# Attention 1 in turned form: scores with the keys down the partitions, denominators spread by an fp32 product, reciprocals of 448 columns on VectorE

## The chip, the cores and the metric

The kernel runs on one core of a Trainium2 chip. The metric is the device time of one execution in microseconds (us), the lower the better. A core has five engines that run side by side, each through a queue of its own in order: TensorE (PE: matrix products, with the loads of their weights shown as PEld), VectorE (DVE), ScalarE (ACT), GpSimd (POOL) and SyncE (SP, which here issues transfers). They wait for each other on semaphores only. TensorE writes into PSUM, eight banks of 512 fp32 columns; VectorE and ScalarE read PSUM, POOL does not.

## The reference

The reference is four layers of cross attention and a feed-forward part, each added to `x` of shape (32, 56, 128), with one context of shape (32, 1500, 96). The change touches the second attention only ("attention 1", tiles `a1m_...`), which computes, of a normalised `x`:

```python
HEADS, DIM_HEAD, SCALE = 16, 64, 64 ** (-0.5)
q = (x @ Wq).reshape(B, N, HEADS, DIM_HEAD).transpose(0, 2, 1, 3)
k = (context @ Wk).reshape(B, M, HEADS, DIM_HEAD).transpose(0, 2, 1, 3)
v = (context @ Wv).reshape(B, M, HEADS, DIM_HEAD).transpose(0, 2, 1, 3)
attn = jax.nn.softmax(jnp.einsum('bhnd,bhmd->bhnm', q, k) * SCALE, axis=-1)
out = jnp.einsum('bhnm,bhmd->bhnd', attn, v)
out = out.transpose(0, 2, 1, 3).reshape(B, N, HEADS * DIM_HEAD) @ Wo + bo
```

Here B = 32 sequences, N = 56 queries each and M = 1500 keys.

## The kernel before

Attention 1 is `attend_heads`, one stage of a program whose stages follow one another. The weights are folded beforehand: `a_w` holds for each head Wq times Wk, so that a query becomes a row of 96 numbers that meets the context itself, and `vo` holds Wv times Wo. A sequence thus has 16 x 56 = 896 rows of queries (`width`), 1500 keys and 96 channels; two sequences form a pair, and there are 16 pairs.

Products run in fp32r, a rounded fp32 format. To keep fp32 accuracy a factor is split into a rounded part and its remainder ("high" and "low"), and a product is the sum of three: high by high, and twice high by low. Queries are split by VectorE (`qhi`, `qlo`), keys and values by POOL (`cxt`, `cn`; lines 1074 and 1077).

The work goes in units of 128 query rows, seven to a sequence, 14 to a pair (`nu`). For a unit TensorE makes the scores, rows down the partitions, in three PSUM banks of 500 keys (`scores`, line 1147, nine products). VectorE takes each bank's maximum (line 1229) and the negated maximum of the three (1232). ScalarE takes the exponential with that as bias and adds up the rows (1279). VectorE adds the three sums and takes the reciprocal, one number for a row (1251, 1253). POOL multiplies the probabilities by it (1099). TensorE transposes them, twelve blocks of 125 keys (`turn`, 1160). ScalarE copies the result rounded (`high_part`, 1290), and VectorE writes the remainder (`low_part`, 1241: one operand in PSUM, one in SBUF). TensorE sums the values over the keys for two or three units at once, 36 products of 256 or 384 columns (`sums`, 1180). ScalarE evacuates the sums into `on_t` (1300); once a pair the output product follows (`project`, 1190) and a copy with the bias (1304). Four times a pair, TensorE makes a quarter of the next pair's queries (`queries`, 1130), which VectorE splits.

The order is written out by hand: `rounds` walks through the units, and each engine's `step` names what it does in unit `u`. The transposes lag by one unit, the remainders by two, the sums by a table (`pieces`).

Of the kernel before, what the change touches and what calls it, by code (L numbers as in the profile page):

```python
# [25 lines left out]
F32 = mybir.dt.float32  # L26
# [948 lines left out]
def attend_heads(nc, g, name, ctx_d, ctx_t, ob, a_w, vo):  # L975
# [17 lines left out]
    with ExitStack() as ctx:
        st = Stage(nc, ctx, name + "m")
        cxt = st.sb("cxt", [C, 2, 2, S], F32R)
        raw, cn = st.sb("raw", [NK, KT * C]), st.sb("cn", [NK, 2, 2, KT * C], F32R)
# [19 lines left out]
        def rounds(eng, step):  # L1016

            for u in range(nu):
                step(0, u, 0)
            for i in range(1, NP):  # L1020
                for u in range(nu):
                    step(i, u, i % 2)
# [1840 lines left out]
```

## Time and profile before

| what | value |
|---|---|
| median of 3 runs | 4450.69 us (4438.69 to 4451.91) |
| profiled execution, its own time | 4448.94 us |
| its span | 4447.2 us |
| TensorE busy | 3863.2 us (87%) |
| VectorE busy | 3315.1 us (75%) |
| ScalarE busy | 2488.7 us (56%) |
| POOL busy | 2077.4 us (47%) |

The profile shows one execution. A busy share is an average over stages that are limited by different things, so a stage is read by itself: windows of its time, the timeline of an engine, and groups of its instructions. Matmul records overlap, since the engine is pipelined: the distance between two starts is what one costs in a full queue, and the duration of a record includes the time until its result has landed. An operation "x32" in a timeline is 32 instructions in a row.

### The profile page before, as it was taken

How to read it: one execution, taken by the hardware profiler on the slowest of the kernel's cores; microseconds unless marked ns; L12 is line 12 of the kernel's file. 1: busy time of each engine (PE TensorE's matmuls, PEld its weight loads, DVE VectorE, ACT ScalarE, POOL GpSimd, SP SyncE). 2: the span in 40 equal slices, each digit the busy share in tenths (PEclk: the TensorE clock that was granted, in tenths of full speed). 3: DMA queues.
4: the chain of work that ended last, by engine and by line, in shares of the span. 5: the costliest groups of instructions: out<-in, count | busy, mean ns of one | idle time of the engine just before them, and what ended most of it. 6: DMA issues, size and time to landing. Idle time of an engine off the chain costs nothing. (4 is left out here: it accounts for less than half of the span.)

```text
span 4447.2 us, 83400 instructions
## 1 busy us (share of the span) xinstructions
PE 3863.2 (87%) x30821; PEld 3216.6 (72%) x30821; DVE 3315.1 (75%) x6324; ACT 2488.7 (56%) x5601; POOL 2077.4 (47%) x2160
## 2 busy tenths in 40 slices
PE   6799999985799999999999867778699999985883
PEld 5577777764799999999999855556477777764752
DVE  1688888866577777777777688898688888875656
ACT  4366666652466666666666556666366666663431
POOL 0223222221577777777777566677223222322500
PEclk7799999996899999999999988899699999996996
DMA  9454554530101001000010100000345445534092
GB/s 342 109 115 105 116 120 106 112 82 8 31 22 32 27 27 32 27 27 27 27 32 27 27 22 20 20 1 1 90 112 121 112 106 121 118 70 113 1 205 55
DMA packets 102313, 318.67 MB, mean 72 GB/s; under 512 B 35494, under 2 KB 44376, under 8 KB 101912
## 3 DMA queue, kind: packets, MB, share of 16 engines
q1 hardware_dynamic: 98328, 294.91, 28.1%
q10 hardware_dynamic: 3584, 18.43, 1.1%
q8 instruction: 249, 4.08, 0.4%
q14 instruction: 152, 1.25, 0.1%
HBM read 146.27 MB, written 19.54 MB: 37 GB/s over the span
## 5 line engine op out<-in xcount | busy, mean ns | idle before, releaser
L1099 POOL TENSOR_TENSOR a1m_prob<-a1m_prob,a1m_den 128x500 f32<-128x500 f32 x672 | 666.2, 1018 | 303.5 <-DVE a1m_den L1253 303.5
L1279 ACT ACTIVATE a1m_prob<-a1m_ps_s,a1m_neg_max 128x500 f32<-128x500 f32 x672 | 446.9, 674 | 486.1 <-DVE a1m_neg_max L1232 486.1
L1229 DVE TENSOR_REDUCE a1m_bank_max<-a1m_ps_s 128x1 f32<-128x500 f32 x672 | 451.9, 678 | 231.6 <-PE a1m_ps_s L1147 231.2
L809 DVE TENSOR_REDUCE a2m_bank_max<-a2m_ps_s 112x1 f32<-112x500 f32 x768 | 481.3, 669 | 86.0 <-PE a2m_ps_s L679 83.7
L809 DVE TENSOR_REDUCE a0m_bank_max<-a0m_ps_s 112x1 f32<-112x500 f32 x768 | 481.6, 669 | 85.3 <-PE a0m_ps_s L679 82.1
L1180 PE MATMUL a1m_ps_o<-a1m_prob_t,a1m_cn 125*96 125x256 f32 (+1 forms) x3456 | 502.8, 299 | 0.4 <-DVE a1m_prob_t L1241 0.4
L1180 PEld LDWEIGHTS a1m_ps_o<-a1m_prob_t,a1m_cn 125*96 125x96 f32 x3456 | 467.5, 161 | 33.2 <-issue 0.6
L1147 PE MATMUL a1m_ps_s<-a1m_cxt,a1m_qhi 96*128 96x500 f32 x1344 | 435.0, 405 | 3.2 <-ACT a1m_prob L1279 1.8
L910 ACT ACTIVATE a0m_prob_t<-a0m_ring 125x448 f32<-125x448 f32 x768 | 382.1, 548 | 94.7 <-PE a0m_ring L633 93.5
L910 ACT ACTIVATE a2m_prob_t<-a2m_ring 125x448 f32<-125x448 f32 x768 | 382.1, 549 | 89.5 <-PE a2m_ring L633 88.3
L1241 DVE TENSOR_TENSOR a1m_prob_t<-a1m_ps_t,a1m_prob_t 125x512 fp32r<-125x512 f32 x672 | 420.2, 680 | 1.5 <-ACT a1m_prob_t L1290 1.4
L633 PE MATMUL a0m_ring<-a0m_qs,a0m_ks 128*125 128x224 f32 x1536 | 364.5, 320 | 13.6 <-DVE a0m_k_lo L803 11.8
L633 PE MATMUL a2m_ring<-a2m_qs,a2m_ks 128*125 128x224 f32 x1536 | 364.2, 319 | 13.7 <-DVE a2m_k_lo L803 11.9
L1290 ACT ACTIVATE a1m_prob_t<-a1m_ps_t 125x512 fp32r<-125x512 f32 x672 | 353.2, 602 | 30.1 <-PE a1m_ps_t L1160 24.3
L1160 PE MATMUL a1m_ps_t<-g_ident,a1m_prob 128*125 128x128 f32 x2688 | 348.5, 278 | 19.5 <-DVE a1m_prob_t L1241 19.5
L1160 PEld LDWEIGHTS a1m_ps_t<-g_ident,a1m_prob 128*125 128x125 f32 x2688 | 327.8, 189 | 27.9 <-POOL a1m_prob L1099 19.2
L633 PEld LDWEIGHTS a0m_ring<-a0m_qs,a0m_ks 128*125 128x125 f32 x1536 | 255.9, 188 | 107.0 <-issue 63.5
L633 PEld LDWEIGHTS a2m_ring<-a2m_qs,a2m_ks 128*125 128x125 f32 x1536 | 256.0, 188 | 106.8 <-issue 63.3
L679 PE MATMUL a2m_ps_s<-a2m_ks,a2m_qs 97*112 97x500 f32 x768 | 308.6, 405 | 18.7 <-POOL a2m_qs L577 7.7
L679 PE MATMUL a0m_ps_s<-a0m_ks,a0m_qs 96*112 96x500 f32 x768 | 309.3, 406 | 17.5 <-issue 6.5
L1147 PEld LDWEIGHTS a1m_ps_s<-a1m_cxt,a1m_qhi 96*128 96x128 f32 x1344 | 238.1, 190 | 38.8 <-ACT a1m_prob L1279 2.5
L1147 PE MATMUL a1m_ps_s<-a1m_cxt,a1m_qlo 96*128 96x500 f32 x672 | 262.0, 390 | 0.0
(748 smaller groups left out, 8469.9 us busy)
## 6 DMA issues: line engine op xcount, KB each, us to landing
a0m_ks<-a0m_k_hi SPq DMA_DIRECT2D x256, 187.5 KB
a2m_ks<-a2m_k_hi SPq DMA_DIRECT2D x256, 187.5 KB
a0m_ks<-a0m_k_lo SPq DMA_DIRECT2D x128, 187.5 KB
a2m_ks<-a2m_k_lo SPq DMA_DIRECT2D x128, 187.5 KB
ctx_t<-pro_tr ACTq DMA_DIRECT2D x32, 562.5 KB
a0m_raw<-ctx_t SPq DMA_DIRECT2D x32, 562.5 KB
a1m_cxt<-ctx_t SPq DMA_DIRECT2D x32, 562.5 KB
a2m_raw<-ctx_t SPq DMA_DIRECT2D x32, 562.5 KB
```

The source lines that it names most:

```text
L633: r = pe.matmul(out[0:NK, q * hr // 2:(q + 1) * hr // 2], ks[0:kt, b, x, k * NK:(k + 1) * NK], qs[0:kt, b, x * hr // 2:(x + 1) * hr // 2], ...
L679: r = pe.matmul(ps_s[0:ur, c, 0:BK], qs[0:kr, b, at:at + ur], ks[0:kr, b, x, c * BK:(c + 1) * BK], start=True, stop=True)
L809: dve.tensor_reduce(bank_max[:, h % 2, u, c:c + 1], ps_s[0:ur, c, 0:BK], AX.X, ALU.max).then_inc(maxed, 1)
L910: act.activation(prob_t[:, k // 4, k % 4, :], ring[where[h % 2, "T", k] % 3][0:NK, 0:hr], ACT.Exp).then_inc(exped, 1)
L1099: pool.tensor_tensor(prob[:, s, at], prob[:, s, at], den[:, s:s + 1].broadcast_to([P, BK]), ALU.mult).then_inc(divided, 1)
L1147: m = pe.matmul(ps_s[:, k, 0:BK], part[:, b, h, rows], cxt[:, h, w, keys], start=(n == 0), stop=(n == 2))
L1160: m = pe.transpose(ps_t[k][0:NK, q * P:(q + 1) * P], prob[:, u % 2, t * NK:(t + 1) * NK], g.ident[:])
L1180: m = pe.matmul(out, cn[:, h, w, t * C:(t + 1) * C], prob_t[:, p, t, at:at + len(units), :], start=(t == 0 and q == 0), stop=(t == KT - 1 ...
L1229: dve.tensor_reduce(bank_max[:, s, k:k + 1], ps_s[:, k, 0:BK], AX.X, ALU.max).then_inc(bank_maxed, 1)
L1241: dve.tensor_tensor(prob_t[:, 1, tiles, place[u], :], ps_t[k][0:NK, :].rearrange("p (t r) -> p t r", t=GT), prob_t[:, 0, tiles, place[u], ...
L1279: act.activation(prob[:, s, k * BK:(k + 1) * BK], ps_s[:, k, 0:BK], ACT.Exp, bias=neg_max[:, s:s + 1], accum_out=bank_den[:, s, k:k + 1]). ...
L1290: act.activation(prob_t[:, 0, k * GT:(k + 1) * GT, place[u], :], ps_t[k][0:NK, :].rearrange("p (t r) -> p t r", t=GT), ACT.Copy).then_inc( ...
```

## The change

Only `attend_heads` is rewritten. The scores are made a second way, turned: the keys stand down the partitions (12 tiles of 125) and the query rows in the columns, half a sequence (448) at a time, so a sequence has 24 slots of 125 x 448. What leaves ScalarE is then already in the form that the value sums need, and the transposes go.

- The row-wise scores stay, but only as high by high and only for the maxima (`row_scores`, 21 products a sequence, with 21 maxima on VectorE), one sequence ahead of the slots and spread over slots 0 to 17 (one a slot, two in slots 5, 11 and 17). The row maxima become shifts: split into two parts, transposed by TensorE into `ps_q` in slot 20 (`shifts`), and spread by VectorE (`keep_shifts`, 16 x 896) over 16 further rows of `qhi`, which face rows of ones or zeros in `cxt` and `at_unit`; the turned product thus subtracts the maximum itself.
- For each slot TensorE makes three turned products (`turned_scores`); ScalarE takes the exponential twice, rounded (`p_hi`) and unrounded (`prob`); the remainder `p_lo` is their difference, both operands in SBUF, made by VectorE for even slots and by POOL for odd ones. Four slots later TensorE adds the values (`sums`, three products of 448 columns into one bank).
- The values carry a column of ones (`cn_hi`, 97 columns), so the 97th row of the sum is the denominator. ScalarE evacuates a half (`o_sb`); an fp32 product with `den_row` copies row 97 onto 96 partitions (`denominators`); VectorE takes the reciprocal of 96 x 448 (`invert`); POOL multiplies (`normalise`). The output product then follows in slot 7 of every second sequence.
- Keys are held for three sequences instead of two (`deep`).

The diff, cut to its core:

```diff
-    nu, heads, hq, nq, width = 2 * HEADS * L // P, HEADS, TC // PAIR, HEADS // (TC // PAIR), HEADS * L
-    su, total, R = nu // 2, nu * NP, 5
+    heads, hq, nq, width = HEADS, TC // PAIR, HEADS // (TC // PAIR), HEADS * L
+    units, slots, lag, deep, R = width // P, 2 * KT, 4, 3, 6
+    rows, hr = BANKS * units, width // 2
+    total = slots * B
+    asks, spread = (9, 11, 13, 15), 18
...
+        def row_products(n, j):
+
+            return range(min(rows, rows * j // 18), min(rows, rows * (j + 1) // 18)) if n + 1 < B else ()
...
         @block.tensor
         def _(pe):
...
+            def shifts(n):
+
+                pe.wait_ge(max_split, n + 1)
+                if n == 0:
+                    pe.wait_ge(q_kept, nq)
+                else:
+                    pe.wait_ge(inverted, 2 * n - 1)
+                pe.transpose(ps_q[0:16, 0:P], shift[:].bitcast(F32), g.ident[:]).then_inc(shift_made, 1)
...
+                pe.matmul(out, cxt[0:C + 16, r, 0, keys], qhi[0:C + 16, i % 2, s, at], start=True, stop=False)
+                pe.matmul(out, cxt[0:C, r, 0, keys], qlo[:, i % 2, s, at], start=False, stop=False)
+                pe.matmul(out, cxt[0:C, r, 1, keys], qhi[0:C, i % 2, s, at], start=False, stop=True).then_inc(turned, 1)
...
+                pe.wait_ge(low_odd if v % 2 else low_even, v // 2 + 1)
+                b = n % 2
+                pe.matmul(ps_o[0:CO, 0:hr], cn_hi[:, b, t, :], p_hi[:, v % R, :], start=(t == 0), stop=False)
+                pe.matmul(ps_o[0:C, 0:hr], cn_lo[:, b, t, :], p_hi[:, v % R, :], start=False, stop=False)
+                pe.matmul(ps_o[0:CO, 0:hr], cn_hi[:, b, t, :], p_lo[:, v % R, :], start=False, stop=(t == KT - 1)
+                          ).then_inc(summed, 1)
...
+                pe.matmul(ps_q[0:C, 0:hr], den_row[:], o_sb[:, h % 2, :], start=True, stop=True).then_inc(den_made, 1)
...
-                pe.wait_ge(o_kept, 6 * (i + 1))
+                pe.wait_ge(normed, 4 * (i + 1))
...
+            def step(n, j):
+                v = slots * n + j
+                if live(v):
+                    turned_scores(n, j)
+                for x in row_products(n, j):
+                    row_scores(n + 1, x)
+                if live(v - lag):
+                    sums(v - lag)
+                h = half_done(n, j, 5, spread)
+                if h is not None:
+                    denominators(h)
+                if projects(n, j, 7):
+                    project(n // 2 - 1)
+                q = asks_of(n, j)
+                if q is not None:
+                    queries(n // 2 + 1, q)
+                if j == 20 and n + 1 < B:
+                    shifts(n + 1)
...
         @block.vector
         def _(dve):
...
+                dve.tensor_tensor(p_lo[:, v % R, :], prob[:, v % 4, :], p_hi[:, v % R, :].bitcast(F32), ALU.subtract
+                                  ).then_inc(low_even, 1)
...
+                dve.reciprocal(rec[:], ps_q[0:C, 0:hr]).then_inc(inverted, 1)
...
+            def step(n, j):
+                for x in row_products(n, j):
+                    maxima(n + 1, x)
+                v = slots * n + j - 1
+                if v % 2 == 0 and live(v):
+                    low_part(v)
+                h = half_done(n, j, 6, spread + 1)
+                if h is not None:
+                    invert(h)
+                q = asks_of(n, j)
+                if q is not None:
+                    queries(n // 2 + 1, q)
+                if j == 18 and n + 1 < B:
+                    row_shifts(n + 1)
+                if j == 21 and n + 1 < B:
+                    keep_shifts(n + 1)
...
         @block.scalar
         def _(act):
...
+                src = turned_at[v % 3][0:NK, 0:hr]
+                act.activation(p_hi[:, v % R, :], src, ACT.Exp).then_inc(exped, 1)
+                act.activation(prob[:, v % 4, :], src, ACT.Exp).then_inc(exped, 1)
```

How it moves the queues, at the places that matter. TensorE before, a unit in the middle of a pair: half of a group of value sums (`ps_o`), a quarter of the next queries (`ps_q`), transposes (`ps_t`), the first of three banks of scores (`ps_s`).

```order
L1180 MATMUL a1m_ps_o<-a1m_prob_t,a1m_cn 96x256 x18
L1130 MATMUL a1m_ps_q<-g_xnt,a_a 96x112 x4
L1160 MATMUL a1m_ps_t<-g_ident,a1m_prob 125x128 x12
L1147 MATMUL a1m_ps_s<-a1m_cxt,a1m_qhi 128x500 x2
L1147 MATMUL a1m_ps_s<-a1m_cxt,a1m_qlo 128x500
```

Each unit repeats this, with queries (`a_a`) in four units of fourteen; the transposes fall away, and the three kinds of score product become two of another shape.

TensorE after, slot 7 of every second sequence: turned scores, one row product, value sums, and the output products (`a_vo`) behind them.

```order
L1205 MATMUL a1m_turned_at<-a1m_qhi,a1m_cxt 125x448
L1206 MATMUL a1m_turned_at<-a1m_qlo,a1m_cxt 125x448
L1207 MATMUL a1m_turned_at<-a1m_qhi,a1m_cxt 125x448
L1181 MATMUL a1m_ps_s<-a1m_cxt,a1m_qhi 128x500
L1218 MATMUL a1m_ps_o<-a1m_p_hi,a1m_cn_hi 97x448
L1219 MATMUL a1m_ps_o<-a1m_p_hi,a1m_cn_lo 96x448
L1220 MATMUL a1m_ps_o<-a1m_p_lo,a1m_cn_hi 97x448
L1244 MATMUL a1m_ps_q<-a1m_on_t,a_vo 128x112 x16
```

The output products stood five units behind the last value sums of their pair; now they stand two slots behind the denominator product of the half that they end with.

VectorE before, one unit: maxima, the remainders of three banks, the denominator.

```order
L1229 TENSOR_REDUCE a1m_bank_max<-a1m_ps_s 128x1 x3
L1232 TENSOR_REDUCE a1m_neg_max<-a1m_bank_max 128x1
L1241 TENSOR_TENSOR a1m_prob_t<-a1m_ps_t,a1m_prob_t 125x4x128 x3
L1251 TENSOR_REDUCE a1m_den<-a1m_bank_den 128x1
L1253 RECIPROCAL a1m_den<-a1m_den 128x1
```

This repeats for each unit; every remainder reads PSUM, and the reciprocal is of one number per row.

VectorE after, slots 16 to 22: two slots' maxima, the low parts of even slots (`p_lo`), the shifts, the reciprocal (`rec`) and the spreading of the shifts (`at_unit`).

```order
L1288 TENSOR_REDUCE a1m_bank_max<-a1m_ps_s 128x1 x3
L1316 TENSOR_TENSOR a1m_p_lo<-a1m_prob,a1m_p_hi 125x448
L1295 TENSOR_REDUCE a1m_neg_max<-a1m_bank_max 128x7
L1297 CAST a1m_shift<-a1m_neg_max 128x7
L1299 TENSOR_TENSOR a1m_shift<-a1m_neg_max,a1m_shift 128x7
L1316 TENSOR_TENSOR a1m_p_lo<-a1m_prob,a1m_p_hi 125x448
L1324 RECIPROCAL a1m_rec<-a1m_ps_q 96x448
L1316 TENSOR_TENSOR a1m_p_lo<-a1m_prob,a1m_p_hi 125x448
L1305 TENSOR_TENSOR a1m_qhi<-a1m_ps_q,a1m_at_unit 16x896
```

The reciprocal of one number per row has become one of 448 columns, in the same queue as the maxima and the low parts; it stands between two low parts and ahead of the spreading of the next sequence's shifts. In slot 6 it stands behind that slot's maximum in the same way.

## Rows read from the trace of the kernel before

**Rows 1.** Windows: busy us (count) of PE, PEld, DVE, ACT, POOL; PEclk, DMA.

```profile
1152.00:1170.00 18.00, 10.49 (x41) 8.17 (x41) 6.94 (x11) 1.40 (x2) 11.46 (x12) 0.58 0.38 97
1500.00:1900.00 400.00, 395.58 (x2711) 365.37 (x2709) 306.09 (x636) 249.96 (x630) 311.88 (x314) 1.00 0.10 29
```

**Rows 2.** Timeline, TensorE in attention 1: start, duration, line, out<-in, form, count.

```profile
1387.68 3.72 PE L1190 MATMUL a1m_ps_q<-g_xn,a_vo 96*128 96x112 f32 x32
1391.24 1.49 PE L1160 MATMUL a1m_ps_t<-g_ident,a1m_prob 128*125 128x128 f32 x12
1392.48 0.69 PE L1147 MATMUL a1m_ps_s<-a1m_cxt,a1m_qhi 96*128 96x500 f32 x2
...
1394.58 3.30 PE L1180 MATMUL a1m_ps_o<-a1m_prob_t,a1m_cn 125*96 125x384 f32 x18
1397.72 1.47 PE L1160 MATMUL a1m_ps_t<-g_ident,a1m_prob 128*125 128x128 f32 x12
```

**Rows 3.** Instructions of `ps_q`: count, ns min/median/max, first and last start.

```profile
L1190 PE MATMUL a1m_ps_q<-a1m_on_t,a_vo x256: 257/275/275, 1302.7 to 2495.0; 96*128 96x112 f32 x128
...
L1222 DVE TENSOR_TENSOR a1m_qlo<-a1m_ps_q,a1m_qhi x68: 620/620/623, 1155.0 to 2521.1; 96x448 fp32r<-96x448 f32 x68
```

**Rows 4.** Timeline, TensorE in the first expert layer: fp32r products of 448 columns.

```profile
2665.10 0.36 PE L2462 MATMUL m0f_ps_y<-m0f_hl,f_w2h 128*128 128x448 f32 x1
...
2668.57 0.37 PE L2478 MATMUL m0f_ps_h<-m0f_xh,f_w1l 128*128 128x448 f32 x1
...
2670.14 0.47 PE L2462 MATMUL m0f_ps_y<-m0f_hh,f_w2h 128*128 128x448 f32 x1
2670.45 0.36 PE L2462 MATMUL m0f_ps_y<-m0f_hl,f_w2h 128*128 128x448 f32 x1
```

**Rows 5.** Groups in attention 1 (window 1300 to 2500): busy us, mean ns, idle.

```profile
L1229 DVE TENSOR_REDUCE a1m_bank_max<-a1m_ps_s 128x1 f32<-128x500 f32 x594 | 399.5, 678 | 202.6 <-PE a1m_ps_s L1147 202.2
...
L1077 POOL TENSOR_TENSOR a1m_cxt<-a1m_cxt 96x500 fp32r<-96x500 f32 x84 | 105.9, 1261 | 6.6
L1077 POOL TENSOR_TENSOR a1m_cn<-a1m_raw,a1m_cn 125x384 fp32r<-125x384 f32 x85 | 85.8, 1009 | 6.7
L1074 POOL TENSOR_TENSOR a1m_cxt<-a1m_cxt,g_zeros 96x500 fp32r<-96x500 f32 x84 | 85.4, 1017 | 0.0
L1074 POOL TENSOR_TENSOR a1m_cn<-a1m_raw,g_zeros 125x384 fp32r<-125x384 f32 x85 | 70.0, 823 | 0.0
```

**Rows 6.** Groups by form: the reciprocals of the program; busy us, mean ns.

```profile
L842 DVE RECIPROCAL a0m_rec<-a0m_ps_m 128x168 f32<-128x168 f32 x64 | 76.7, 1198 | 14.4 <-PE a0m_ps_m L711 14.4
...
L2614 DVE RECIPROCAL mx_t<-mx_t 128x1792 f32<-128x1792 f32 x1 | 11.4, 11353 | 0.0
```

**Rows 7.** Subtractions by line: count, ns min/median/max, first and last start.

```profile
L2533 DVE TENSOR_TENSOR m0f_xl<-m0f_xe,m0f_xh x16: 625/1458/1633, 2601.7 to 2686.2; 128x448 fp32r<-128x448 f32 x16
...
L2497 POOL TENSOR_TENSOR m0f_hl<-m0f_hid,m0f_hh x64: 1142/1162/1576, 2606.5 to 2695.9; 128x448 fp32r<-128x448 f32 x64
...
L1241 DVE TENSOR_TENSOR a1m_prob_t<-a1m_ps_t,a1m_prob_t x672: 677/680/693, 1181.7 to 2531.4; 125x512 fp32r<-125x512 f32 x168
```

**Rows 8.** ScalarE in attention 0: five exponentials in a row; an evacuation by line.

```profile
603.89 2.27 ACT L910 ACTIVATE a0m_prob_t<-a0m_ring 125x448 f32<-125x448 f32 x5
...
L918 ACT ACTIVATE a0m_o_sb<-a0m_ps_o x64: 543/543/544, 182.4 to 980.9; 128x448 f32<-128x448 f32 x64
```

**Rows 9.** Timeline where attention 1 starts and ends; a VectorE memset group.

```profile
1164.49 0.62 DVE L1222 TENSOR_TENSOR a1m_qlo<-a1m_ps_q,a1m_qhi 96x448 fp32r<-96x448 f32 x1
...
2541.93 0.35 ACT L1304 ACTIVATE g_addt<-a1m_ps_q,a_ob 128x112 f32<-128x112 f32 x1 [3.92 <-PE a1m_ps_q L1190]
...
L881 DVE MEMSET a0m_raw<- 1x3000 f32 x1 | 2.6, 2558 | 60.5 <-PEq L71 60.5
```

**Rows 10.** Timeline, TensorE in attention 0: a product of 500 columns and the next.

```profile
604.12 0.39 PE L679 MATMUL a0m_ps_s<-a0m_ks,a0m_qs 96*112 96x500 f32 x1
604.34 0.45 PE L711 MATMUL a0m_ps_m<-a0m_av_sum,a0m_sel 128*128 128x168 f32 x2
```

More of the change, by code:

```diff
@@ L1013, in attend_heads @@
         ctx_v = ctx_d.rearrange("b (p t) c -> p b (t c)", t=KT)
+        prepared_all = 7
         block = ctx.enter_context(nc.Block())
[L1016 to L1022, printed above, removed]
[L1023 to L1028 removed]
@@ L1030, in up, with sequences @@
-        def up(v):
-            return not isinstance(v, int) or v > 0
-        def among(v, n):
-            return not isinstance(v, int) or 0 <= v < n
-        def projects(i, u):
-            return u == (tail if isinstance(i, int) and i == NP else 8) and among(i - 1, NP)
+        def sequences(step):
+            for n in range(-1, B):
+                for j in range(slots):
+                    step(n, j)
+            for j in range(9):
+                step(B, j)
+        def row_products(n, j):
+            return range(min(rows, rows * j // 18), min(rows, rows * (j + 1) // 18)) if n + 1 < B else ()
@@ L1069, in _ @@
+            for r in range(deep):
+                sp.wait_ge(keys_in[r], 16 * len(range(r, B, deep)))
+            sp.wait_ge(vals_in, 32 * B)
         @block.gpsimd
         def _(pool):
-            def split(whole, high, low, made, done, count):
-                rows, wide = whole.shape
-                pool.tensor_tensor(high, whole, g.zeros[0:rows, 0:1].broadcast_to([rows, wide]), ALU.add
-                                   ).then_inc(made, 1)
-                pool.wait_ge(made, count)
-                pool.tensor_tensor(low, whole, high.bitcast(F32), ALU.subtract).then_inc(done, 1)
@@ L1120, in _ @@
+            for c in range(BANKS):
+                keys_hi(0, c)
+                keys_lo(0, c)
+            pool.wait_ge(prepared, prepared_all)
+            sequences(step)
         @block.tensor
@@ L1319, in _, with step @@
-            rounds(act, step)
+            def step(n, j):
+                h = half_done(n, j, lag, KT + lag)
+                if h is not None:
+                    keep_sums(h)
+                if projects(n, j, 8):
+                    out(n // 2 - 1)
+                if live(slots * n + j):
+                    exps(n, j)
+            sequences(step)
 RING = 4
```

432 lines of the change are left out of this document (214 added, 218 removed).

## The prediction

> **What bounds the kernel now.** I first read the windows of attention 1's stage [rows 1]: in 400 us TensorE is busy 395.6 at a granted clock of 1.00, while VectorE has 306, POOL 312 and ScalarE 250. So this stage is TensorE's own work, and what counts is the distance from one of its instructions to the next, not the duration in a record, since records overlap. From TensorE's timeline [rows 2]: nine score products of 500 columns take 1394.58 - 1392.48 = 2.10 us, 0.233 each; 18 value products of 384 columns 3.14, 0.174 each; 12 transposes 1392.48 - 1391.24 = 1.24; and 16 output products, fp32 and so two instructions each, 3.56, which is 0.111 an instruction of 112 columns. The instructions that read or write `ps_q` [rows 3] give the pace: the output products of pair 0 begin at 1302.7 and those of pair 14 end with a start at 2495.0, 31 x 0.111 = 3.4 after their first. Fourteen pairs take 2491.6 - 1302.7 = 1189, so a pair 84.9 and a sequence **42.5 us**. The stage runs from its last query piece (1165.1) to the last output (2541.93 + 0.35 = 2542.3) [rows 9].
>
> **TensorE's work after the change**, per sequence. Removed: 84 transposes, and two of the three products of the row-wise scores. Added: the turned scores. Turned scores are 24 slots x 3 = 72 products of 448 columns, value sums another 72. The same form and width stands in the expert layers [rows 4]: 17 steps from 2665.10 to 2668.57, 0.204 each; 144 x 0.204 = 29.4. Row products: 21 x 0.233 = 4.9. The two denominator products are fp32 of 448 columns, four times the 112 that take 0.111 an instruction, so at most 0.44 and, with the fixed part paid once, about 0.40; two instructions, two products: 1.6. Queries and output products are unchanged, 3.56 each per pair, 3.6 per sequence; the transpose of the shifts 0.1. Sum **39.6**, 2.9 below now. That gain is the sum of full columns; the question is what TensorE now waits for, as it takes its queue in order.
>
> **What the other engines pay.** VectorE: 21 maxima at 0.68 [rows 5]; 12 low parts; two reciprocals. These are not in the trace at 448 columns, but at 168 and 1792 columns they take 1.198 and 11.353 [rows 6], 6.25 ns a column, so 1.198 + 280 x 6.25 ns = **2.95 us**; the two widths enclose 448, so I give no range. The low part subtracts two SBUF tiles, which the same operation of 448 columns does in the expert layers in 0.625 to 1.633 us, median 1.458, beside a POOL that does the like in 1.16 [rows 7]. The present low part, with one operand in PSUM, is never disturbed: 0.677 to 0.693 beside a POOL that is busy 78% of the time. POOL will have 12 low parts at 1.16, two normalisations at about 1.1 and the splits of keys and values, 3 x (1.26 + 1.01 + 1.02 + 0.82) = 12.3 [rows 5]: 28.4 us a sequence, about 65%. So a low part on VectorE costs 0.625 to 1.46; I take **1.05**, 0.625 a third of the time and 1.25 for the rest. VectorE then has 14.3 + 12.6 + 5.9 + 0.5 (three small ones) + 1.1 (spreading the shifts, 896 columns where 448 take 0.62 [rows 3]) = 34.4, and in every second sequence the queries' eight operations of 0.62 = 5.0 more. ScalarE: 48 exponentials at 2.27 / 5 = 0.454 and two evacuations at 0.54 [rows 8], about 24. On average nobody but TensorE is full; the waits are local.
>
> The Trainium skill (SBUF — State Buffer, Who interferes with whom) says that a VectorE instruction with two SBUF inputs and a GpSimd instruction that reads SBUF exclude each other for a whole instruction, whichever began first. Rows 7 bear that out, and by that rule alone the mean would be an estimated 0.625 + 0.65 x 0.58 = 1.0, a sum lower by about 2 us in all. The Trainium skill (VectorE: DVE Perf Modes, First, the fixed hardware budget) gives the reciprocal's divide a repeat count of 8; at 0.96 GHz that would be an estimated 3.7 us for 448 columns and 37 us more in the sum. The rows show six cycles a column, and they decide.
>
> **Three places where TensorE waits.** (1) Outputs, every second sequence. The order puts the denominator product at the end of slot 5, the reciprocal behind the maximum of slot 6, the normalisation on POOL in slot 7 and the output products at the end of TensorE's slot 7. From the start of slot 6: three turned products 0.61, the row product ends 0.39 later (the record of one [rows 10]) at 1.0, maximum 1.7, reciprocal 4.65, POOL 5.8. TensorE is through slots 6 and 7 (each 6 x 0.204 + 0.233 = 1.46) at 2.9. It waits **2.9**, 1.45 per sequence. Behind it in TensorE's queue stand the turned scores that feed ScalarE; POOL and VectorE catch up meanwhile. (2) Shifts, every sequence. The transpose in slot 20 writes `ps_q` and so waits for the reciprocal of slot 19, and that stands behind two maxima of slot 17, low part 16, three small operations and low part 18. From the start of slot 17: the row products end at 1.0 and 1.23, maxima 2.36, low part 3.4, shifts 3.95, low part 5.0, reciprocal 7.95. TensorE gets there after 1.69 + (1.22 + 0.8) + 1.22 + 1.22 = 6.15. It waits **1.8**; with low parts of 0.625 it would be 0.95, with 1.46 it is 2.6. (3) Twice a sequence the first value sum of a half waits for ScalarE's evacuation of the single bank `ps_o`: two exponentials (0.454 + 0.55 after the turned scores' end at 0.8) and 0.54 end about 0.9 after the next slot's start, where TensorE arrives at 0.85: 0.15 each, 0.3. Restarts after these waits (0.31 from 2670.14 to 2670.45, instead of 0.204 [rows 4]) cost 0.3, and POOL, which falls behind while it waits for the reciprocal, some 0.2. Together 4.05: a sequence takes 39.6 + 4.05 = **43.65**, 1.15 more than now.
>
> **Start and end.** Now the first sequence's units start at once. After the change, seven preparing writes stand on VectorE (3000 columns 2.56 [rows 9], so 1500 about 1.3, the small ones 1.1: 5.0), then the first sequence's 21 maxima alone, 14.3, its shifts, 2.0, and about 3 because TensorE has idled and the clock starts low (0.58 is granted in the window in which the stage begins now [rows 1]; two slots of 1.46 take twice as long): the first slot counts from 1165.1 + 24.4 = 1189.5. Behind the last slot come four value sums 2.4, evacuation 0.6, denominators 1.0, reciprocal 3.0, normalisation 1.2, outputs 3.8, copy 0.4: 12.4. Against 32 equal sequences fall away the first pair's queries and the last pair's outputs (7.2), the last sequence's row products and shift wait (6.7) and one wait for outputs (2.9). The stage ends at 1189.5 + 12.4 - 16.8 + 32 x 43.65 = 1185.1 + 1396.8 = 2581.9, 39.6 later than now; it would break even at 42.4 a sequence. Nothing else in the kernel changes, nor does any DMA: key and value loads are asked for half a sequence or more ahead. The profiled execution's own time is 4448.94 (span 4447.2), 0.04% under the median 4450.69; with 39.6 on top these are 4488.5 and 4490.3. I forecast **4490**.
>
> **Rivals.** (a) *The low parts slip between POOL's instructions.* At 0.625 the shift wait is 0.95 and only the wait for the outputs and the evacuations stay: 39.6 + 1.45 + 0.95 + 0.3 = 42.3, 3.5 us less than now, **4447**. For it speaks that 0.625 occurs in rows 7; against it the median there and POOL's 65%. (b) *Faster.* As (a), and the products at 0.199, if their overhead is that of 500 columns in attention 0 (604.12 to 604.34, 0.22 [rows 10], against 0.233 here): 144 x 0.0055 = 0.8 less, 41.5, so **4421**. The expert layers speak against it. (c) *VectorE becomes the engine that sets the pace* where the low part costs its median, 1.46: then an odd sequence has 14.3 + 17.5 + 5.9 + 1.6 = 39.3 on VectorE and with about 2 of its own waits 41.3, above TensorE's 36 and waits; an even one is TensorE's 43.1 + 2.9 + 2.6 + 0.6 = 49.2. The mean, 45.25, gives 51 us more than my sum: **4541**. It decides from a low part of about 1.2 on; POOL's idle third speaks against it. All keep the wait for the outputs, which rests on the reciprocal; if that took 0.62, like a copy, the sum would be near 40.2 a sequence and 4380, and the three widths' one slope excludes that.
>
> **Numbers.** My case 0.56, (c) 0.14, (a) 0.17, (b) 0.13. A measurement of this kernel tells 0.3% (13 us) from no change; (c) and my case are slower, (a) is the same, (b) faster: 0.70, 0.17, 0.13. The range reaches from (b) to beyond (c): 4425 to 4550.
>
> **What would show it.** Spacing of 0.204 between turned products; reciprocals of 2.95; low parts on VectorE from 0.625 to 1.6, mean near 1.05, with maxima undisturbed; TensorE idle about 2.9 before every second group of outputs (released by POOL) and about 1.8 before the transpose of the shifts (released by the reciprocal); pairs at 87 us instead of 84.9. The forecast is wrong if VectorE's queue has no lag at slots 6 and 17, or if the low parts hold up sums or exponentials in other slots too.

## The result

The changed kernel takes 4569.99 us (median of 4 runs, 4568.53 to 4571.94), the kernel before beside it 4450.94: a ratio of 1.027 with a 95% interval of 1.026 to 1.029, 119 us more. The forecast was 4490 in a range of 4425 to 4550: the direction was right, the size was not, and the time lies outside the range. The profiled execution has a span of 4566.8 us.

Windows of attention 1 of the changed kernel (columns as in [rows 1]):

```profile
1300.00:2400.00 1100.00, 1013.61 (x4819) 829.99 (x4818) 847.76 (x1027) 585.88 (x1207) 750.52 (x622) 0.94 0.09 26
1500.00:1900.00 400.00, 369.35 (x1757) 301.92 (x1757) 310.95 (x375) 216.37 (x447) 274.82 (x228) 0.95 0.09 25
```

Two things differ from [rows 1]. TensorE is no longer full: in 1100 us it is idle 86. And its granted clock is below 1.00. The first was forecast, the second was not.

What TensorE waited for in the 1100 us (total us, times, longest; the loads of weights have rows of their own and are left out):

```profile
PE a1m_ps_q L1191 <- DVE a1m_rec L1324: 38.6, 24, 2.0
PE a1m_ps_q L1244 <- POOL g_xn L1108: 16.6, 6, 2.8
PE a1m_ps_q L1244 <- POOL a1m_on_t L1108: 16.6, 6, 2.8
PE a1m_ps_o L1218 <- POOL a1m_p_lo L1116: 7.6, 23, 0.5
PE a1m_ps_o L1218 <- DVE a1m_p_lo L1316: 5.4, 12, 0.5
```

These are the shifts' wait (1.6 each on the mean, 1.3 and 1.9 by turns), the outputs' wait (2.8 in every second sequence, behind POOL's normalise) and small waits of the sums for low parts. The outputs' wait follows the chain of the forecast. Here is the timeline of all engines around one group, from the denominators (L1238) over a low part, a maximum, the reciprocal and the normalise to the first five of the 32 output instructions:

```profile
1738.52 0.92 PE L1238 MATMUL a1m_ps_q<-a1m_o_sb,a1m_den_row 97*96 97x448 f32 x2
...
1739.06 1.27 DVE L1316 TENSOR_TENSOR a1m_p_lo<-a1m_prob,a1m_p_hi 125x448 fp32r<-125x448 f32 x1
...
1740.32 0.68 DVE L1288 TENSOR_REDUCE a1m_bank_max<-a1m_ps_s 128x1 f32<-128x500 f32 x1
...
1740.91 2.94 DVE L1324 RECIPROCAL a1m_rec<-a1m_ps_q 96x448 f32<-96x448 f32 x1
...
1743.94 1.12 POOL L1108 TENSOR_TENSOR g_xn<-a1m_o_sb,a1m_rec 96x448 f32<-96x448 f32 x1 [4.09 <-DVE a1m_rec L1324]
...
1745.12 1.11 PE L1244 MATMUL a1m_ps_q<-g_xn,a_vo 96*128 96x112 f32 x5 [2.76 <-POOL g_xn L1108]
```

What came behind that wait was not in the forecast. TensorE's timeline over the same group:

```profile
1741.99 0.37 PE L1220 MATMUL a1m_ps_o<-a1m_p_lo,a1m_cn_hi 125*97 125x448 f32 x1
1745.12 6.87 PE L1244 MATMUL a1m_ps_q<-g_xn,a_vo 96*128 96x112 f32 x32 [2.76 <-POOL g_xn L1108]
1751.66 0.71 PE L1205 MATMUL a1m_turned_at<-a1m_qhi,a1m_cxt 112*125 112x448 f32 x1
1752.18 0.57 PE L1206 MATMUL a1m_turned_at<-a1m_qlo,a1m_cxt 96*125 96x448 f32 x1
1752.55 0.57 PE L1207 MATMUL a1m_turned_at<-a1m_qhi,a1m_cxt 96*125 96x448 f32 x1
...
1755.88 0.37 PE L1218 MATMUL a1m_ps_o<-a1m_p_hi,a1m_cn_hi 125*97 125x448 f32 x1
1756.09 0.36 PE L1219 MATMUL a1m_ps_o<-a1m_p_hi,a1m_cn_lo 125*96 125x448 f32 x1
```

The 32 output instructions take 1751.66 - 1745.12 = 6.54 us instead of 3.56 [rows 2], and the next slot's products stand 0.37 apart (1752.55 - 1752.18) instead of 0.204 [rows 4]; at 1755.88 the spacing is 0.21 again. The windows of 2 us around it (the columns of PE, then PEclk third from the end) say why:

```profile
1740.00:1742.00 2.00, 2.00 (x12) 1.62 (x10) 2.00 (x3) 1.43 (x4) 0.00 (x0) 1.00 0.00 0
1742.00:1744.00 2.00, 0.35 (x2) 0.00 (x0) 2.00 (x2) 0.53 (x2) 0.06 (x1) 1.00 0.00 0
1744.00:1746.00 2.00, 0.88 (x5) 0.89 (x6) 2.00 (x2) 0.00 (x0) 2.00 (x3) 0.87 0.00 0
1746.00:1748.00 2.00, 2.00 (x12) 2.00 (x11) 0.48 (x1) 0.00 (x0) 2.00 (x2) 0.50 0.00 0
...
1754.00:1756.00 2.00, 2.00 (x7) 1.66 (x6) 0.26 (x1) 0.32 (x2) 0.00 (x0) 0.57 0.00 0
1756.00:1758.00 2.00, 2.00 (x16) 1.83 (x15) 1.75 (x3) 0.80 (x2) 1.13 (x1) 1.00 0.00 0
```

After the wait the granted clock is 0.50, the level of 1.2 GHz, for some ten microseconds, though TensorE is busy from the start of the outputs on, and then 1.00 again, 2.4 GHz. Summed over the windows, 2 x (1 - clock) each, this group lost 5.1 us to the clock, more than the wait itself. Each of the twelve groups of outputs in the stretch lost as much (the last is cut off by its end); behind the 24 waits for the shifts the clock fell only once, for 1.7 us. The Trainium skill (TensorE: Matmul & The Clock Gate, HAM oscillation — how this bites in real kernels) describes a wait that returns with every tile and lets the clock fall each time, so that the price is paid once a tile. This trace agrees for the outputs, with 5.1 us per pair, though what TensorE waits for here is POOL and not a transfer.

So the time of a sequence splits up. In the 1100 us the second turned product (L1206) ran 573 times, 24 to a sequence: 23.9 sequences, 46.1 us each. Idle are 86.4 / 23.9 = 3.6, the clock took 62.7 / 23.9 = 2.6, and 39.9 are left for the work. The forecast had 39.6 of work and 4.05 of waits.

### The profile page after: what moved, and what is told of

Its sections match the earlier page's. It is cut to its first block and busy times, and to the rows that moved or that the text cites. A ratio compares the mean times of both kernels' runs of the same rounds, so it can differ in the third digit from the quotient of the medians.

```text
span 4566.8 us, 76809 instructions
## 1 busy us (share of the span) xinstructions
PE 3883.6 (85%) x28069; PEld 3088.5 (68%) x28069; DVE 3401.4 (74%) x5555; ACT 2426.3 (53%) x5089; POOL 2026.6 (44%) x1936
## 5 line engine op out<-in xcount | busy, mean ns | idle before, releaser
L1372 ACT ACTIVATE a1m_p_hi<-a1m_turned_at 125x448 fp32r<-125x448 f32 x768 | 418.3, 545 | 553.7 <-PE a1m_turned_at L1207 551.7
L1116 POOL TENSOR_TENSOR a1m_p_lo<-a1m_prob,a1m_p_hi 125x448 fp32r<-125x448 f32 x384 | 511.1, 1334 | 259.4 <-ACT a1m_prob L1373 259.2
L1316 DVE TENSOR_TENSOR a1m_p_lo<-a1m_prob,a1m_p_hi 125x448 fp32r<-125x448 f32 x384 | 401.0, 1044 | 72.6 <-ACT a1m_prob L1373 70.5
L1373 ACT ACTIVATE a1m_prob<-a1m_turned_at 125x448 f32<-125x448 f32 x768 | 413.6, 539 | 0.0
L1205 PE MATMUL a1m_turned_at<-a1m_qhi,a1m_cxt 112*125 112x448 f32 x768 | 321.3, 418 | 1.2 <-DVE a1m_qhi L1305 1.2
L1218 PE MATMUL a1m_ps_o<-a1m_p_hi,a1m_cn_hi 125*97 125x448 f32 x768 | 293.0, 381 | 19.0 <-POOL a1m_p_lo L1116 9.7
L1206 PE MATMUL a1m_turned_at<-a1m_qlo,a1m_cxt 96*125 96x448 f32 x768 | 288.3, 375 | 0.0
L1207 PE MATMUL a1m_turned_at<-a1m_qhi,a1m_cxt 96*125 96x448 f32 x768 | 285.7, 372 | 0.0
L1220 PE MATMUL a1m_ps_o<-a1m_p_lo,a1m_cn_hi 125*97 125x448 f32 x768 | 284.3, 370 | 0.0
L1219 PE MATMUL a1m_ps_o<-a1m_p_hi,a1m_cn_lo 125*96 125x448 f32 x768 | 284.1, 370 | 0.0
```

Of the source, the lines that this page charges most:

```text
L1116: pool.tensor_tensor(p_lo[:, v % R, :], prob[:, v % 4, :], p_hi[:, v % R, :].bitcast(F32), ALU.subtract).then_inc(low_odd, 1)
L1205: pe.matmul(out, cxt[0:C + 16, r, 0, keys], qhi[0:C + 16, i % 2, s, at], start=True, stop=False)
L1206: pe.matmul(out, cxt[0:C, r, 0, keys], qlo[:, i % 2, s, at], start=False, stop=False)
L1218: pe.matmul(ps_o[0:CO, 0:hr], cn_hi[:, b, t, :], p_hi[:, v % R, :], start=(t == 0), stop=False)
L1316: dve.tensor_tensor(p_lo[:, v % R, :], prob[:, v % 4, :], p_hi[:, v % R, :].bitcast(F32), ALU.subtract).then_inc(low_even, 1)
L1372: act.activation(p_hi[:, v % R, :], src, ACT.Exp).then_inc(exped, 1)
```

## The experiments

All go from the changed kernel. The theory at the start (A): the wait for the outputs, itself 2.9, takes the clock with it. The rival (B): the outputs and the slots behind them are slow for another reason than the wait. Later it was asked where the rest of the waiting sits. Line numbers are those of each run's own kernel, so an operation is best followed by the names of its tiles. The last three columns are of the windows from 1300 to 2400: sequences (count of the second turned product by 24; for the kernel before, 1100 us by its 42.5), TensorE's idle us, and us lost to the clock (summed over 550 windows of 2 us).

| kernel | median us | ratio to before (95%) | sequences | idle | lost to the clock |
|---|---|---|---|---|---|
| before | 4450.94 | 1 | 25.9 | 11.5 | 0 |
| after | 4569.99 | 1.027 (1.026 to 1.029) | 23.9 | 86.4 | 62.7 |
| e1_fill | 4501.75 | 1.012 (1.010 to 1.015) | 25.1 | 54.6 | 15.4 |
| e2_outputs_later | 4462.52 | 1.003 (1.002 to 1.004) | 25.8 | 60.5 | 10.2 |
| e3_shifts_later | 4562.97 | 1.025 (1.023 to 1.027) | 23.9 | 87.3 | 59.8 |
| e4_both_later | 4474.31 | 1.005 (1.004 to 1.007) | 25.7 | 66.9 | 13.6 |
| e5_all_later | 4448.54 | 0.999 (0.998 to 1.000) | 26.4 | 35.7 | 20.5 |
| e6_copy | 4383.95 | 0.984 (0.982 to 0.986) | 27.5 | 13.9 | 0 |
| e7_recip_first | 4508.10 | 1.012 (1.011 to 1.014) | 25.0 | 70.9 | 35.8 |
| e8_psum_low | 4520.81 | 1.016 (1.014 to 1.017) | 24.9 | 73.8 | 41.0 |
| e9_own_bank | 4479.02 | 1.007 (1.005 to 1.009) | 25.4 | 71.6 | 20.5 |
| e10_best | 4418.42 | 0.995 (0.993 to 0.996) | 26.7 | 38.6 | 6.8 |
| e11_best_late | 4461.87 | 1.003 (1.002 to 1.004) | 25.8 | 54.2 | 39.3 |
| e12_recip_after | 4380.42 | 0.983 (0.982 to 0.985) | 27.6 | 11.3 | 0 |

**e1_fill** puts 13 products whose result nobody reads into TensorE's queue ahead of the outputs, where it waited.

```diff
                 if projects(n, j, 7):
+                    if n + 1 < B:
+                        fill(n + 1, 9)
                     project(n // 2 - 1)
```

> In slot 7 of every second sequence 13 further products of 500 columns stand ahead of the output products, into the bank that the next row product overwrites, so that TensorE works where it waited 2.9 us; nothing that counts is changed. Theory A (the wait for the outputs lets TensorE's clock fall to 1.2 GHz, and the output products and slots 8 and 9 run at half speed, about 4.8 us lost each time): the granted clock stays at 1.00 there, the outputs take 3.6 us instead of 6.9, and the time falls by 15 x 4.8 = 72 us to about 4500 although TensorE has more to do. Rival B (the clock falls because of the fp32 output products themselves, or for a reason that has nothing to do with the wait): outputs stay at 6.9 us, 4570 to 4575.

Measured: 4501.75, as theory A had it, 68 us less than the changed kernel. Nothing but useless work was added. Windows:

```profile
1300.00:2400.00 1100.00, 1045.44 (x5187) 853.46 (x5186) 881.70 (x1076) 614.81 (x1265) 783.24 (x650) 0.99 0.10 27
```

The outputs no longer run at half clock; the 15.4 us that are still lost stand in 9 places behind the shifts' wait, where the changed kernel lost 1.7 in one. So the fall behind the outputs' wait comes from TensorE's standing still, and not from the outputs. The wait itself is spent either way, so the 68 us are the clock's price, less what the clock newly took behind the shifts.

**e2_outputs_later** moves the outputs from slot 7 to 9, their copy from 8 to 10, and each query piece one slot on.

```diff
-    asks, spread = (9, 11, 13, 15), 18
+    asks, spread = (10, 12, 14, 16), 18
...
-                if projects(n, j, 7):
+                if projects(n, j, 9):
```

> The output products stand in slot 9 instead of 7 (their copy in 10, the queries in slots 10, 12, 14 and 16), nothing else. Theory A: the normalisation ends 5.8 us after the start of slot 6 and slot 9 ends at 5.84, so the wait of 2.9 us shrinks to some 0.3, the clock stays up, and 15 x (2.6 + 4.8) = 111 us go: 4459. Rival B (clock falls with the output products, not with the wait): only 15 x 2.6 = 39 go: 4531. Rival C (VectorE sets the pace, so a wait that is removed comes back elsewhere): less than 40 go, and new waits for maxima or low parts appear on TensorE.

Measured: 4462.52, 107 less than the changed kernel: wait and clock together. What is left, of TensorE's waits:

```profile
PE a1m_ps_q L1191 <- DVE a1m_rec L1324: 45.1, 26, 1.9
PE a1m_ps_o L1218 <- POOL a1m_p_lo L1116: 8.4, 25, 0.5
```

The shifts' wait now makes up most of the idle time; it returns in each sequence, with a fall of the clock in 6 of 26.

**e3_shifts_later** moves the shifts' transpose from slot 20 to 22, and their spreading from 21 to 22; **e4_both_later** is e2 and e3 together.

```diff
-                if j == 20 and n + 1 < B:
+                if j == 22 and n + 1 < B:
                     shifts(n + 1)
```

> The transpose of the shifts stands in slot 22 instead of 20, and VectorE spreads them in 22 instead of 21; nothing else. Theory A: the transpose's wait of about 1.7 us for the reciprocal goes (two slots are 2.44 us), 31 x 1.7 = 53: 4517; the outputs' wait and the clock that falls behind it stay as they are. Rival C (VectorE sets the pace): the wait comes back in slot 0 of the next sequence, where the turned scores wait for the spread shifts, and the time stays within 15 us of 4570.

> Both moves at once, outputs to slot 9 and shifts to slot 22. Theory A, gains add: 4570 - 111 - 53 = 4406, which would be below the kernel before (4451). Rival C: once TensorE no longer waits at these two places, VectorE, which needs about 36 us in a sequence without queries, is as long as TensorE's 36 there, and waits for low parts or maxima take back some 30 us: about 4440.

Measured: 4562.97, which is the time of theory C, and 4474.31, above both theories and 12 above e2. The wait did come back elsewhere, but not at slot 0, where theory C had it: the shifts no longer wait, but the sums do. TensorE's longest entry in e3, beside the outputs' wait, which stays at 2.8:

```profile
PE a1m_ps_o L1218 <- POOL a1m_p_lo L1116: 48.7, 48, 2.3
```

POOL's low part of an odd slot stands in its queue behind the normalise, and that waits for the same reciprocal. While the transpose kept TensorE waiting, this wait was hidden.

**e5_all_later** adds to e4 that POOL normalises in slots 8 and 22 instead of 7 and 19.

```diff
-                h = half_done(n, j, 7, 19)
+                h = half_done(n, j, 8, 22)
                 if h is not None:
                     normalise(h)
```

> Outputs in slot 9 and shifts in slot 22 as in the run with both moves, and POOL's normalisation moved too, from slot 7 to 8 and from 19 to 22, behind the odd low parts that stood behind it. Theory A2 (the shifts' wait came back because TensorE, no longer held at slot 20, met the low part of slot 19, which POOL holds behind a normalisation that waits for the reciprocal): sums no longer wait some 1.9 us for POOL in each sequence, and of the 4462 of the outputs' move alone another 31 x 1.7 = 53 go: 4410. Rival C (VectorE sets the pace): the wait moves on to VectorE's low parts or maxima, 4450 to 4475.

Measured: 4448.54, no different from before, and next to theory C in time. The sums no longer wait, so POOL's order was what held them; the transpose waits again, in every second sequence. The timeline there (the product with the denominators, VectorE, and the transpose at its end):

```profile
1758.13 0.92 PE L1238 MATMUL a1m_ps_q<-a1m_o_sb,a1m_den_row 97*96 97x448 f32 x2
...
1759.24 1.03 DVE L1297 CAST a1m_shift<-a1m_neg_max 128x7 fp32r<-128x7 f32 x1
...
1760.31 2.05 DVE L1299 TENSOR_TENSOR a1m_shift<-a1m_neg_max,a1m_shift 128x7 fp32r<-128x7 f32 x1
...
1762.28 0.61 DVE L1316 TENSOR_TENSOR a1m_p_lo<-a1m_prob,a1m_p_hi 125x448 fp32r<-125x448 f32 x1
...
1762.82 2.94 DVE L1324 RECIPROCAL a1m_rec<-a1m_ps_q 96x448 f32<-96x448 f32 x1
...
1765.91 0.27 PE L1191 MATMUL a1m_ps_q<-g_ident,a1m_shift 128*16 128x128 f32 x1 [1.98 <-DVE a1m_rec L1324]
```

The product with the denominators was done by 1759.05 (1758.13 + 0.92), but the reciprocal starts at 1762.82, behind a low part and two operations on 7 columns that take 1.03 and 2.05 us while POOL works.

**e6_copy** puts a copy in the reciprocal's place. It leaves out the division: the normalise multiplies by the denominators themselves.

```diff
-                dve.reciprocal(rec[:], ps_q[0:C, 0:hr]).then_inc(inverted, 1)
+                dve.tensor_copy(rec[:], ps_q[0:C, 0:hr]).then_inc(inverted, 1)
```

> VectorE copies the denominators instead of taking their reciprocals (so the attention is multiplied by its denominators, not divided); place, waits and shapes are the same. What the 448-column reciprocal costs by itself: 0.62 instead of 2.95, 2.33 less. Theory A: the outputs' wait shrinks from 2.9 to some 0.6 and the clock stays up, 15 x (2.3 + 4.8) = 107, the shifts' wait of 1.7 goes, 31 x 1.7 = 53: 4410. Rival B (the clock falls with the output products whatever waits): 4570 - 35 - 53 = 4482. Rival D (the engines' averages decide, VectorE has 5 us less in a sequence but was not full): above 4520.

Measured: 4383.95, lower than any of the theories had it: 186 less than the changed kernel, and 70 less than the kernel before beside it (4453.55). The window, and the copy's group:

```profile
1300.00:2400.00 1100.00, 1086.06 (x5518) 897.83 (x5517) 851.89 (x1180) 675.40 (x1391) 846.06 (x714) 1.00 0.11 29
...
L1324 DVE COPY a1m_rec<-a1m_ps_q 96x448 f32<-96x448 f32 x56 | 34.2, 612 | 0.0
```

TensorE is full again at clock 1.00. So, with the order as it is, the 2.33 us between a reciprocal (2.944) and a copy (0.612), 64 times, 149 us of VectorE's time, are the root of the waits for the shifts and the outputs and of the clock's fall; of the sums' 13 us, 5 are left.

**e7_recip_first** puts the reciprocal ahead of its slot's maximum and low part in VectorE's queue.

```diff
             def step(n, j):
+                h = half_done(n, j, 6, spread + 1)
+                if h is not None:
+                    invert(h)
                 for x in row_products(n, j):
                     maxima(n + 1, x)
```

> On VectorE the reciprocal stands ahead of its slot's maximum (slot 6) and ahead of low part 18 (slot 19), nothing else. Theory A: the outputs' wait shrinks from 2.9 by the maximum's 0.7 to 2.2, the shifts' from 1.7 by a low part to 0.7: 15 x 0.7 + 31 x 1.0 = 41, so 4529 if the clock falls after 2.2 us as well, and 4457 if it stays up. Rival C (VectorE sets the pace): it has the same work, so no more than 15 us.

Measured: 4508.10, between the two cases. The outputs' wait shrank:

```profile
PE a1m_ps_q L1191 <- DVE a1m_rec L1324: 26.5, 25, 1.4
...
PE a1m_ps_q L1244 <- POOL g_xn L1108: 12.7, 6, 2.1
```

The clock still fell after the outputs' waits of 2.1, in 10 of 12 places, but nine of these cost 3.4 us instead of 5.1. So the price was graded, and the expectation's two cases, all or nothing, were both wrong.

**e8_psum_low** lets VectorE's low part take its first operand from PSUM, the turned scores, in place of the exponentials; the remainders of even slots are then others. TensorE's turned products wait, in addition, until that low part has read its bank.

```diff
-                dve.tensor_tensor(p_lo[:, v % R, :], prob[:, v % 4, :], p_hi[:, v % R, :].bitcast(F32), ALU.subtract
+                dve.tensor_tensor(p_lo[:, v % R, :], turned_at[v % 3][0:NK, 0:hr], p_hi[:, v % R, :].bitcast(F32), ALU.subtract
```

> VectorE's low parts subtract from the turned scores in PSUM instead of from the unrounded exponentials in SBUF (so the remainders of even slots are wrong), with a wait of TensorE that keeps the bank until then; POOL's low parts are as they were. Theory A (two SBUF operands are what makes VectorE and POOL hold each other up): VectorE's low parts take 0.62 to 0.68 all, POOL's 1.16 instead of 1.33, the shifts' wait shrinks by about 0.9, and 31 x 0.9 = 28 us go, with up to 15 more for sums that wait for POOL: 4530 to 4545; the outputs' wait and its clock stay. Rival (the spread of 0.55 to 2.2 has another cause): low parts stay near 1.04 in the mean, 4565 to 4575.

Measured: 4520.81, 49 less, more than expected. Groups of the same stretch, in e8 and then in the changed kernel:

```profile
L1116 POOL TENSOR_TENSOR a1m_p_lo<-a1m_prob,a1m_p_hi 125x448 fp32r<-125x448 f32 x298 | 341.3, 1149 | 216.6 <-ACT a1m_prob L1375 216.6
...
L1318 DVE TENSOR_TENSOR a1m_p_lo<-a1m_turned_at,a1m_p_hi 125x448 fp32r<-125x448 f32 x299 | 182.4, 610 | 47.8 <-ACT a1m_prob L1375 47.8
...
L1116 POOL TENSOR_TENSOR a1m_p_lo<-a1m_prob,a1m_p_hi 125x448 fp32r<-125x448 f32 x287 | 383.5, 1339 | 181.2 <-ACT a1m_prob L1373 181.2
...
L1316 DVE TENSOR_TENSOR a1m_p_lo<-a1m_prob,a1m_p_hi 125x448 fp32r<-125x448 f32 x287 | 306.5, 1068 | 42.7 <-ACT a1m_prob L1373 42.5 <-issue 0.3
```

With one operand in PSUM the low parts take 610 ns on VectorE and 1149 on POOL; with two in SBUF they take 1068 and 1339, so both engines lose. The Trainium skill (SBUF — State Buffer, Who interferes with whom) says that VectorE and GpSimd shut each other out from a shared pair of ports. This pair of runs agrees. Of the 49 us, some 27 are the clock's (each of the twelve falls in the stretch cost 3.4 instead of 5.1, and there are 16 pairs) and some 20 the shifts' wait (0.96 on the mean instead of 1.6).

**e9_own_bank**, **e10_best** and **e11_best_late** take the transpose out of the bank that the reciprocal reads: it writes a bank of the row scores, free by then, and the waits that guarded the shared bank go. e9 is e2 with that, e10 has POOL's later normalise of e5 too, and e11 moreover the transpose in slot 22.

```diff
-                pe.transpose(ps_q[0:16, 0:P], shift[:].bitcast(F32), g.ident[:]).then_inc(shift_made, 1)
+                pe.transpose(ps_s[0:16, 0, 0:P], shift[:].bitcast(F32), g.ident[:]).then_inc(shift_made, 1)
```

> The shifts' transpose writes a bank of the row scores instead of the one that the reciprocal reads, and stays in slot 20; the outputs are in slot 9 as in e2_outputs_later. Theory A (what is left of the loss is the shifts' wait for the reciprocal, 45 us in 26 sequences of e2, 1.7 each, 32 x 1.7 = 55): 4463 - 55 = 4408, TensorE's clock 1.00. Theory C (the wait only changes its owner: GpSimd's low part stands behind the normalise, which waits for the same reciprocal, and the sums wait for it): 4465 to 4480, as e4_both_later gave, with the sums' wait for GpSimd's low part at 55 us or more in a stretch of 1100.

> The same, and GpSimd normalises in slots 8 and 22 instead of 7 and 19, so that nothing in any queue stands directly behind the reciprocal. Theory A: TensorE's work sets the time, as with a copy in place of the reciprocal: 4370 to 4390, clock 1.00, 28 sequences in 1100 us (39.3 each), faster than before by 1.5%. Theory C (VectorE's queue itself is late: low parts behind the reciprocal, and the two small subtractions of the shifts that GpSimd holds up to 2 us): 4420 to 4450, with a wait of the transpose for the shifts.

> As e10_best, with the transpose in slot 22. Against e5_all_later it changes the transpose's bank alone: theory A (the shifts' wait for the bank and the clock's fall behind it are what kept e5_all_later at 4449): 4370 to 4390 and no wait of the transpose. If e10_best is late by the small subtractions and not by the bank, this one is 10 to 30 below it; otherwise the two agree within 10.

Measured: 4479.02, 4418.42 and 4461.87. e9 went by theory C: the sums wait for POOL 65.8 us, again behind the normalise. e10 is below the kernel before by 0.5% (ratio 0.993 to 0.996), next to the lower end of C, not at A. TensorE's waits in e10:

```profile
PE a1m_turned_at L1201 <- DVE a1m_qhi L1296: 26.0, 14, 1.9
PE a1m_ps_s L1187 <- DVE a1m_shift L1290: 12.6, 13, 1.0
```

Now slot 0 waits for the multiplication that spreads the shifts, since that stands behind the reciprocal in VectorE's queue. e11, which was expected within 10 of e10 or below it, was 43 above it. A later transpose puts the spreading behind a further low part:

```profile
PE a1m_turned_at L1201 <- DVE a1m_qhi L1296: 54.2, 14, 4.1
```

**e12_recip_after** draws the conclusion: e10, with the first half's product of the denominators in slot 21, the reciprocal in 22 behind the spreading of the shifts, and the normalise in slot 1 of the next sequence.

```diff
-    asks, spread = (10, 12, 14, 16), 18
+    asks, spread = (10, 12, 14, 16), 21
...
-                h = half_done(n, j, 8, 22)
+                h = half_done(n, j, 8, -1)
+                if j == 1 and n > 0:
+                    h = 2 * n - 2
```

> As e10_best, with the first half's fp32 product in slot 21, its reciprocal in slot 22, behind the multiplication that writes the shifts' rows, and its normalise in slot 1 of the next sequence. In e10_best the turned product of slot 0 waited for that multiplication 26 us in 14 of 27 sequences, behind the reciprocal on VectorE, and the clock fell in 4 places of the stretch at 1.7 us each. Theory A (the place of the reciprocal in VectorE's queue is the last of it): those 33 us of 1100 go, and 4418 comes to 4375 to 4395, the time of the copy in its place. Theory C (VectorE is simply full, 977 of 1100 us busy in e10_best, so that the wait moves to the low parts behind the reciprocal): 4405 to 4430, with a wait of the sums for VectorE's low part.

Measured: 4380.42 (before beside it 4454.61), as theory A had it: 1.7% faster than the kernel before and 190 us below the changed one, with the same instructions (the transpose's bank apart). Windows:

```profile
1300.00:2400.00 1100.00, 1088.73 (x5560) 903.52 (x5559) 1006.11 (x1181) 677.33 (x1395) 915.44 (x719) 1.00 0.11 29
```

TensorE's waits in the same stretch:

```profile
PE a1m_ps_s L1189 <- DVE a1m_shift L1292: 10.1, 14, 0.7
PE a1m_turned_at L1203 <- DVE a1m_qhi L1298: 1.1, 5, 0.2
```

TensorE is busy 1088.7 of 1100, VectorE 1006: it is nearly full, but nobody waits for it at the wrong moment. Theory C, that VectorE is simply too full, falls with this run.

## Why the prediction was wrong

Its steps, in its order:

- **TensorE's work**, 39.6 a sequence: 39.9 by the split above, and (1100 - 11.3) / 27.6 = 39.4 in e12. Right.
- **Sizes on the other engines.** The instructions by line:

```profile
L1324 DVE RECIPROCAL a1m_rec<-a1m_ps_q x64: 2941/2944/2954, 1220.8 to 2645.0; 96x448 f32<-96x448 f32 x64
L1108 POOL TENSOR_TENSOR a1m_on_t<-a1m_o_sb,a1m_rec x32: 1122/1274/1407, 1223.9 to 2573.6; 96x448 f32<-96x448 f32 x32
...
L1316 DVE TENSOR_TENSOR a1m_p_lo<-a1m_prob,a1m_p_hi x384: 551/626/2186, 1192.8 to 2639.3; 125x448 fp32r<-125x448 f32 x192
L1116 POOL TENSOR_TENSOR a1m_p_lo<-a1m_prob,a1m_p_hi x384: 1117/1387/1632, 1192.9 to 2641.2; 125x448 fp32r<-125x448 f32 x192
```

  The reciprocal (2.95 forecast) is right. VectorE's low part (1.05) is right in its mean, 1044 ns over all 384, but not in its spread: of the 287 in the stretch from 1300 to 2400, half take up to 0.75 us and a fifth 1.3 or more. POOL's low part, a mean of 1334 ns, was taken at 1.16, the undisturbed value, and the normalise at 1.1, where the median is 1.27: the loss beside the other engine was charged to VectorE alone, and e8 shows that both pay. The three small operations on the shifts were put at 0.5 together; they take 0.5 in one sequence and 2.0 in the next:

```profile
1405.33 0.17 DVE L1297 CAST a1m_shift<-a1m_neg_max 128x7 fp32r<-128x7 f32 x1
1405.54 0.17 DVE L1299 TENSOR_TENSOR a1m_shift<-a1m_neg_max,a1m_shift 128x7 fp32r<-128x7 f32 x1
...
1811.98 0.92 DVE L1297 CAST a1m_shift<-a1m_neg_max 128x7 fp32r<-128x7 f32 x1
1812.93 0.94 DVE L1299 TENSOR_TENSOR a1m_shift<-a1m_neg_max,a1m_shift 128x7 fp32r<-128x7 f32 x1
```

  ScalarE's sum, given as about 24, is 22.9, and the reciprocal's slope rests on two widths, not three; neither changes the forecast.
- **The three places.** The outputs' wait was put at 2.9 and is 2.8, by the chain that was forecast: right. The shifts' wait was put at 1.8 and is 1.6 on the mean, but by turns 1.3 and 1.9, behind small operations of 0.5 and of 2.0; low part 18, put at 1.05, takes 0.62 and 0.61 behind the two groups shown above. So the place is right, and its size near by errors that cancel, in part luck. The third place did not come as forecast: the sums were to wait 0.3 for ScalarE's evacuation and some 0.2 for POOL, and what TensorE's rows show is waits for the low parts of POOL and VectorE, 13 us in 23.9 sequences, 0.5. That the sums agree is luck. In all, idle time is 3.6 a sequence, where the places and POOL's share, without the restarts, had 3.75.
- **The step that failed: "Restarts after these waits ... cost 0.3".** That term, the price of the work behind a wait, was taken from a restart in the expert layers [rows 4], 0.1 us late and at full clock. Behind the outputs' wait the clock fell to 0.50 each time. The whole term measures 2.6 a sequence in place of 0.3. The 2.3 that it was too small make, in 32 sequences, 74 of the 80 us that are missing, and e1, which fills the wait and so keeps the clock up there, is 68 us faster. The step "Start and end" had a clock of 0.58 from [rows 1] after an idle stretch, so the trace of before showed the mechanism; it was charged to the start alone.
- **Start and end.** The forecast counted the slots from 1189.5, with 3 us for the low clock in it. The first turned product starts at 1188.8 and the clock is 0.50 up to about 1192.5, which costs 1.9, so the slots count from about 1190.7: near. The last copy of the outputs starts at 2656.4 and takes 0.35, where 2581.9 was forecast for the end: 75 of the missing us lie up to there, nearly all of them in the pairs. The other 5 lie behind the stage, which takes 1910.0 to the end of the span where it took 1904.9; their cause stays open, and four runs of the kernel before differ by 13.
- **The rivals.** (c), 4541, is nearest in time, but not by its mechanism: the low part would have had to cost 1.2 or more on the mean and costs 1.04. No rival had the clock. The remark that a reciprocal as quick as a copy would give 4380 stands: e6 gave 4384.

The prediction named two signs of being wrong. The first, no lag of VectorE, did not come. The second, low parts that hold up the sums in other slots, came with 0.5 us a sequence in the changed kernel, and at size only in e3, e4 and e9.

## What to carry to other kernels

A wait on TensorE that returns in every tile may have to be charged twice, with its length and with the work behind it at half clock. Here the outputs' wait cost 2.8 us and 5.1, and filling it with useless products was worth 68 us in all; the shifts' wait of 1.3 to 1.9 cost its length and, in 23 of 24 places, nothing more. So the granted clock behind a wait is the row to look at. Moving the instruction that waits for a long operation gained 107 us in e2, where no other wait took its place, but e3, e9 and e11 only changed the owner of the wait. What paid in the end was to list everything that stands behind the reciprocal in each queue, to part the banks, and to put the reciprocal behind all that is due sooner (e12). The same instructions in another order, and the transpose in another bank, made the difference between 2.7% slower and 1.7% faster.

## What was not expected of the hardware

- The clock's price is not given by the length of the wait alone. Waits of 2.8 us ahead of the narrow outputs lost 5.1 us each in the changed kernel and 3.4 in e8; waits of 4.1 ahead of the turned products lost 3.4 at ten places of e11 and 1.7 at three; after waits of 1.5 to 1.9 it fell in some places (6 of 26 in e2) and not in others. What decides between these was not tried.
- Operations on 7 columns, all in SBUF (a cast of one tile, a subtraction of two), took 0.17 us each or, beside POOL's subtractions, up to 1.03 and 2.05 us. In the changed kernel the subtraction took 0.17 and 0.94 by turns, and the transpose behind the reciprocal waited 1.3 and 1.9 in step with it. Its mean, 0.554 there, is 0.166 in e8, with VectorE's low parts off SBUF, but 0.166 in e6 as well, where they are in SBUF. So the low parts' operands alone don't decide it; that it depends on which of POOL's instructions it meets was not tried.
